# A two-layer sandwich block on eight cores: engine programs reordered, chunk 0 transposed by TensorE, weights loaded in quarters

**Profiler page.** How to read it: one execution, slowest core, us unless ns; L and a number is a source line. 1 busy time by engine, 2 the same in 40 slices (tenths; PEclk the granted TensorE clock), 3 DMA queues, 4 the chain that set the end, 5 groups by cost and what they waited for, 6 DMA issues and landing times.

```text
span 927.1 us, 11670 instructions; the slowest of 8 cores (923.1 to 927.1 us)
## 1 busy us (share of the span) xinstructions
PE 770.5 (83%) x3328; PEld 334.5 (36%) x3328; DVE 633.1 (68%) x926; ACT 560.8 (60%) x782; POOL 194.6 (21%) x429
## 2 busy tenths in 40 slices
PE   0069798989898999989778999799794958949894
PEld 0024343434343444434323434244341423424341
DVE  5037697896979896967996385865748667473724
ACT  3033959767886969687894747272653907445244
POOL 3000101010010103001023154061531606223224
PEclk9999999999999999999977888778897988979998
DMA  9975502509080444338949636344552435505012
GB/s 182 179 184 114 126 11 80 148 15 304 1 227 1 137 92 149 79 92 179 181 120 257 185 120 163 94 139 107 182 136 91 159 71 180 137 17 118 22 72 91
DMA packets 98927, 114.57 MB, mean 124 GB/s; under 512 B 70064, under 2 KB 74160, under 8 KB 98864
## 3 DMA queue, kind: packets, MB, share of 16 engines
q1 hardware_dynamic: 90528, 101.25, 39.4%
q0 software_dynamic: 8336, 12.58, 8.6%
HBM read 76.06 MB, written 33.55 MB: 118 GB/s over the span
## 4 chain that ended last, share of the span: by engine, by line
PE 25%; DVE 24%; issue 18%; POOL 10%; ACT 9%; DMA 7%; SPq 5%; DVEq 1%; POOLq 0%; ACTq 0%
PE PS L409 13%; PE PS L391 8%; DVE gb L785 7%; DMA ln1F<-ln 5%; POOL tmp L263 4%; PE PS L463 4%; POOL rs L263 3%; ACT junk L498 3%; SPq L191 3%; DVE dq L753 2%; DVE r L739 2%; SPq L181 2%; DVE ln L828 2%; DVE xc L834 2%; DMA qt<-y 2%
## 5 line engine op out<-in xcount | busy, mean ns | idle before, releaser
L463 PE MATMUL PS<-xc,w_a 128*128 128x512 bf16 x512 | 133.9, 431 | 62.0 <-DVE ob L879 53.4
L409 PE MATMUL PS<-w_c,hb 128*128 128x512 bf16 x512 | 118.7, 393 | 20.8 <-ACT xc L521 14.7
L391 PE MATMUL PS<-xc,w_a 128*128 128x512 bf16 x512 | 113.3, 382 | 5.7 <-ACT xc L521 5.7
L391 PE MATMUL PS<-xc,w_b 128*128 128x512 bf16 x512 | 111.8, 379 | 1.4 <-ACT r L506 1.4
L463 PEld LDWEIGHTS PS<-xc,w_a 128*128 128x128 bf16 x512 | 54.7, 108 | 141.2 <-issue 108.5
L397 PE MATMUL PS<-ln1F,diag 128*128 128x512 bf16 x256 | 59.3, 391 | 54.1 <-DMA ln1F<-ln 54.1
L521 ACT ACTIVATE xc<-PS,vecs_sb 128x512 bf16<-128x512 f32 x64 | 43.8, 684 | 83.0 <-PE PS L397 48.6
L745 DVE TENSOR_TENSOR_SCAN ub<-r,ub,lcol 128x512 f32<-128x512 bf16 x64 | 82.2, 1285 | 7.1 <-DVE r L739 1.2
L409 PEld LDWEIGHTS PS<-w_c,hb 128*128 128x128 bf16 x512 | 50.5, 100 | 89.1 <-issue 40.2
L274 POOL TENSOR_SCALAR tmp<-mv 128x2 f32<-128x2 f32 x16 | 8.0, 502 | 327.1 <-DVE mv L725 327.1
L785 DVE TENSOR_TENSOR_SCAN gb<-gb,hcar,tb 128x512 f32<-128x512 f32 x64 | 76.1, 1262 | 0.0
(11 more groups left out here) (109 smaller groups left out, 1175.8 us busy)
## 6 DMA issues: line engine op xcount, KB each, us to landing
xin<-x SPq DMA_DIRECT2D x44, 512.0 KB, 6.1
y<-ob SPq DMA_DIRECT2D x8, 2048.0 KB, 9.5
qt<-y SPq DMA_DIRECT2D x32, 512.0 KB, 5.5
y<-ob SPq DMA_DIRECT2D x32, 512.0 KB, 3.0
ub<-x SPq DMA_DIRECT2D x12, 512.0 KB, 5.0
gb<-x SPq DMA_DIRECT2D x8, 512.0 KB, 6.8
w_a<-wr POOLq DMA_DIRECT2D x2, 1024.0 KB, 20.2
w_b<-wi POOLq DMA_DIRECT2D x2, 1024.0 KB, 32.8
```

The lines of the kernel that those rows point to most:

```text
L391: mm = pe.matmul(bank(m), wsb[name][:, k, m * 128:(m + 1) * 128], xc[:, k, :], start=(k == 0), stop=(k == KC - 1))
L409: mm = pe.matmul(bank(j), act[:, k, s * 128:(s + 1) * 128], rhs(k)[:, half * 512:(half + 1) * 512], start=(k == 0), stop=(k == KC - 1))
L463: mm = pe.matmul(bank(m), wsb["fk"][:, k, m * 128:(m + 1) * 128], xk[:, k, :], start=(k == 0), stop=(k == KC - 1))
```

**Timings so far.**

| | before |
|---|---|
| time, median of 3 (lowest to highest) | 930.27 us (929.75 to 930.28) |
| span of the profiled execution, slowest core (all cores) | 927.1 us (923.1 to 927.1) |
| TensorE matmul busy, instructions | 770.5 us (83%), 3328 |
| VectorE busy | 633.1 us (68%) |
| ScalarE busy | 560.8 us (60%) |
| GpSimd busy | 194.6 us (21%) |
| mean granted TensorE clock, cores 0 to 5 / cores 6 and 7 | 0.938 to 0.947 / 0.925 and 0.927 |
| granted clock of core 7, 500 to 560 / 600 to 640 us | 0.81 / 0.78 |
| granted clock of core 5, 500 to 560 / 600 to 640 us | 0.97 / 1.00 |

**Reference program.**

```python
x = x + _layernorm(attn(_layernorm(x)))      # attn: gated linear recurrence
x = x + _layernorm(ffn(_layernorm(x)))

# attn, D = 1024
x_conv = causal_depthwise_conv(x, conv_weight, conv_bias)      # 4 taps
r_t = sigmoid(x_conv @ Wr_w.T + Wr_b);  i_t = sigmoid(x_conv @ Wi_w.T + Wi_b)
a_t = power(sigmoid(log_a), 8.0 * r_t)
b_t = sqrt(clip(1.0 - a_t * a_t, 1e-06, None)) * (i_t * x_conv)
log_A = clip(cumsum(log(clip(a_t, 1e-07)), axis=1), -80.0, None)
h = exp(log_A) * cumsum(b_t * exp(-log_A), axis=1)
return rmsnorm(h @ out_w.T, norm_w)

# ffn, x_prev = x shifted by one token
xr = mu_r * x + (1 - mu_r) * x_prev;  xk = mu_k * x + (1 - mu_k) * x_prev
return sigmoid(xr @ W_r.T) * (square(relu(xk @ W_k.T)) @ W_v.T)
```

**Patch.** The weights come in a layout prepared on the host, `wr` and `wi` in quarters. Chunk 0 is transposed by TensorE through PSUM and copied out by ScalarE, not by DMA. The 32 diagonal matrices are made by one VectorE instruction. The convolution of chunk c+1 is split around the first half of the output projection. `-log a` is folded into the clamp ahead of the scan, so that the exponentials take four feature blocks in one instruction. `norm3` moves from VectorE to ScalarE, and in the feed-forward layer it and its transposes run one chunk further ahead. `evict_v` takes 1024 columns instead of 512, and the first operation of `ln4_rstd` falls away. Stores of raw outputs go by tile, and the feed-forward programs of all engines are in a new order.

```diff
+            for n in range(4):
+                quarter(w_b, "wi", "w_wi", n)     # GpSimd; quarter(w_a, "wr", ...) ahead of it
...
+            def quarter(tile, name, sem, n):
+                lo, hi = n * 2 * D, (n + 1) * 2 * D
+                weight(tile[:, lo:hi], name, "%s%d" % (sem, n), lo, hi)
...
 # TensorE, start
-            transposed("tr1", 0)
+            for s in range(SUB):
+                on.wait_ge("ln1", s + 1)
+                for m in range(KC):
+                    mm = pe.transpose(tbank(s)[:, m * 128:(m + 1) * 128], ln1[:, s, m * 128:(m + 1) * 128],
+                                      ident[:, :])
+                mm.then_inc(S["pt"], 1)
...
 # TensorE, attention chunk
+                    for q in range(2):
+                        on.wait_ge("sgi", 8 * c + 2 * q + 2)
+                        conv(c + 1, q)
...
+                    token_pair(hb, ow, "po", 0, out_bank(c - 1, 0))
+                    on.wait_ge("sgi", 8 * c + 8)
+                    token_pair(hb, ow, "po", 1, out_bank(c - 1, 1))
+                    for q in range(2, 4):
+                        on.wait_ge("xc", n_xc(c + 1, 2 * (q - 2) + 1))
+                        conv(c + 1, q)
+                    on.wait_ge("oe", SUB * (c - 1) + 1)
+                    token_pair(hb, ow, "po", 2, out_bank(c - 1, 2))
...
 # ScalarE
+            def feature_major(s):
+                on.wait_ge("pt", s + 1)
+                a.activation(ln1F[:, :, HALO + s * 128:HALO + (s + 1) * 128],
+                             tbank(s).rearrange("p (m t) -> p m t", m=KC), AF.Copy, bias=0.0, scale=1.0
+                             ).then_inc(S["lnx"], 1)
...
-            def exp_s(c, m):
+            def exp_s(c, hf):
+                fs = slice(4 * hf, 4 * hf + 4)
+                a.activation(ub[:, fs, 1:CH + 1], r16[:, fs, :], AF.Exp, bias=0.0, scale=-2.0
+                             ).then_inc(S["es"], 1)
...
+            def norm3(c, s):
+                a.activation(n3[:, s, :], X[c % 3][:, s, :], AF.Identity, bias=nb3[:, i:i + 1],
+                             scale=rs3[:, i:i + 1]).then_inc(S["n3"], 1)
...
 # ScalarE, feed-forward
+            for c in range(2, NCH):
+                square_v(c - 1, 3)
+                norm4(c - 1, 1)
+                if c + 2 < NCH:
+                    square_o(c + 2, 0)
+                    square_o(c + 2, 1)
+                relu(c, 0)
+                norm4(c - 1, 2)
...
+                for s in range(SUB):
+                    sig_f(c, s)
...
+                square_v(c, 1)
+                if c + 2 < NCH:
+                    norm3(c + 2, 0)
+                    norm3(c + 2, 1)
+                square_v(c, 2)
+                norm4(c, 0)
...
 # VectorE, feed-forward
-                        for s in range(SUB):
-                            norm3(c + 1, s)
...
+            for c in range(2, NCH):
+                evict_v(c - 1, 3)
+                add_y(c - 1, 0)
+                if c < LAST:
+                    shift_diff(c + 1)
...
+                add_y(c - 1, 2)
+                square_k(c, 0)
+                if c < LAST:
+                    mix_k(c + 1)
+                add_y(c - 1, 3)
+                square_k(c, 1)
+                if c < LAST:
+                    mix_r(c + 1)
+                    halo_f(c + 1)
...
+                evict_v(c, 0)
+                evict_v(c, 1)
+                evict_v(c, 2)
```

More of the change, by code:

```diff
@@ L110, in build_nc @@
         ob = sb("ob", [128, SUB, D], F32)
-        qt = [sb("qt%d" % i, [128, D], F32) for i in range(SUB)]
+        qt = sb("qt", [128, SUB, D], F32)
         ln1 = sb("ln1", [128, SUB, D], BF16)
@@ L192, in transpose_t3, with load_q, store_y @@
                                            ).then_inc(S["tr3%d" % s], 16)
[L194 to L199, removed]
+            def load_q(c, s):
+                if c >= 1:
+                    on.wait_ge("x2", SUB * (c - 1) + s + 1)
+                if c == 2:
+                    on.wait_ge("sto%d" % s, 16 * NCH)
+                else:
+                    on.wait_ge("sto%d" % s, 16 * (c + 1))
+                sp.dma_start(qt[:, s, :], rows(y_h, c, s)).then_inc(S["lQ%d" % s], 16)
             def load_X(c, s):
                 sp.dma_start(X[c % 3][:, s, :], rows(x_h, c, s)).then_inc(S["lX%d%d" % (c % 3, s)], 16)
+            def store_y(c, s):
+                on.wait_ge("y", SUB * c + s + 1)
+                sp.dma_start(rows(y_h, c, s), ob[:, s, :]).then_inc(S["sty%d" % s], 16)
             sp.dma_start(vecs[:, :], vecs_h[:, :]).then_inc(S["vecs"], 16)
@@ L206, in sync_program @@
                 load_x(0, s)
[L207 to L212, removed]
-            for c in range(NCH):
[L214 to L218, removed]
-                    for s in range(SUB):
[L220 to L224, removed]
+            for s in range(SUB):
+                load_x(1, s)
+            for s in range(SUB):
+                transpose_t1(1, s)
+                load_x(2, s)
+            for c in range(NCH):
+                if c >= 2:
+                    store_o(c - 2, 2)
+                    store_o(c - 2, 3)
+                if c >= 1 and c < LAST:
+                    for s in range(SUB):
+                        transpose_t1(c + 1, s)
+                        if c + 2 < NCH:
+                            load_x(c + 2, s)
+                if c == 1:
+                    sp.dma_start(nw[:, :], bass.AP(normw_h, 0, [[0, 128], [1, D]])).then_inc(S["nwl"], 16)
+                if c == 3:
+                    for s in range(SUB):
+                        load_q(0, s)
+                if c == LAST - 1:
                     for s in range(SUB):
@@ L227, in sync_program @@
                         load_X(0, s)
-                if c == 6:
-                    load_q(1)
+                if c == LAST:
+                    for s in range(SUB):
+                        load_q(1, s)
+                    transpose_t3(0)
                 if c >= 1:
-                    store_o(c - 1)
+                    store_o(c - 1, 0)
+                    store_o(c - 1, 1)
+            store_o(LAST - 1, 2)
+            store_o(LAST - 1, 3)
             on.wait_ge("u", 2 * NCH)
@@ L237, in sync_program @@
                 load_X(2, s)
[L238 to L242, removed]
-                if c + 3 < NCH:
[L244 to L249, removed]
+            store_o(LAST, 0)
+            store_o(LAST, 1)
+            load_q(2, 0)
+            store_o(LAST, 2)
+            load_q(2, 1)
+            transpose_t3(1)
+            store_o(LAST, 3)
+            load_q(2, 2)
+            load_q(2, 3)
+            for c in range(1, NCH):
+                if c == 1:
+                    store_y(0, 0)
+                    load_X(3, 0)
+                    for s in range(SUB):
+                        load_q(3, s)
+                    for s in range(1, SUB):
+                        store_y(0, s)
+                        load_X(3, s)
+                    transpose_t3(2)
+                else:
+                    for s in range(SUB):
+                        store_y(c - 1, s)
+                        if c + 2 < NCH:
+                            load_X(c + 2, s)
+                if c + 3 < NCH:
+                    for s in range(SUB):
+                        load_q(c + 3, s)
+                if c + 2 < NCH:
+                    transpose_t3(c + 2)
+            for s in range(SUB):
+                store_y(LAST, s)
             for s in range(SUB):
@@ L392, in gate @@
                                    start=(k == 0), stop=(k == KC - 1))
                 mm.then_inc(S[sem], 1)
[L395 to L398, removed]
-                mm.then_inc(S["pc"], 1)
-            def transposed(name, c):
-                for s in range(SUB):
-                    on.wait_ge("%s%d" % (name, s), 16 * (c + 1))
@@ L420, in fv, with conv @@
-            def fv(k):
-                return fva[:, k, :] if k < 4 else fvb[:, k - 4, :]
-            on.wait_ge("a_set", 17)
-            on.wait_ge("v_set", 17)
-            transposed("tr1", 0)
-            for m in range(KC):
-                conv(m)
+            def conv(c, q):
+                for t in (2 * q, 2 * q + 1):
+                    for tap in range(4):
+                        n = t * 4 + tap
+                        mm = pe.matmul(bank(conv_bank(c, t)), fvd[:, n * 128:(n + 1) * 128],
+                                       ln1F[:, t, HALO - 3 + tap:HALO - 3 + tap + CH],
+                                       start=(tap == 0), stop=(tap == 3))
+                mm.then_inc(S["pc"], 1)
@@ new lines, in token_pair, with ow, fr @@
+            def token_pair(act, rhs, sem, s, b):
+                for half in range(2):
+                    for k in range(KC):
+                        mm = pe.matmul(bank(b + half), act[:, k, s * 128:(s + 1) * 128], rhs(k, half * 512),
+                                       start=(k == 0), stop=(k == KC - 1))
+                mm.then_inc(S[sem], 1)
+            def ow(k, lo):
```

(318 more changed lines are left out.)

611 lines of the change are left out of this document (234 added, 377 removed).

**Outcome.** Change in run time: -2.6%.

The changed kernel takes 909.15 us (median of four, 900.77 to 939.43) against 930.01 us before: ratio 0.9744, 95% interval 0.9696 to 0.9791 (the execution at 939.43 us, 4% above the fastest, is not in the ratio; its core 0 ended at 937.6 us, the others by 903.6 us, and nothing on record shows whether that was a disturbance or the kernel's own spread). It is faster, by a quarter of what was forecast, and outside the range. Before, the cores ended within 4 us of each other; now they end at 844.4 to 905.3 us in one execution. Which core is late changes from execution to execution: core 0 ended at 844.4 us in the profiled one and at 898.9 us in another.

What follows compares the result with a forecast made beforehand. TensorE was taken to bound most of the kernel, with gains at four places where it stands still: 930 - 25 - 12 - 7 - 48 = 838 us, range 808 to 876.

Steps and rivals of the forecast that it cites:

- The start: Kernel start: TensorE transposes chunk 0, removing the 54.1 us DMA wait; gates then wait for weights, so 25 us gained.
- The passage: Passage to the feed-forward layer: the 8.6 us wait for the first mix and its neighbours give 7 us.
- Attention: Attention chunks: the 14.7 us before the output projection, spent on evictions of the convolution, should mostly go: 12 us.
- Feed-forward: Feed-forward layer: of 65 us, including 53.4 us in eight waits, 48 us counted as gained with the norm a chunk ahead.
- The mechanism given: Feed-forward waits, nominally for V's eviction, really await the next chunk's mix behind norm, transpose and shift; 12.3 to 12.8 us in later chunks.
- The lowered clock that the forecast feared: Feed-forward layer: a lowered clock, 19.24 us for 64 matmuls, now costs directly where waits used to absorb it.
- The way to slower that was named: In-order ScalarE and GpSimd queues lengthen the last seven feed-forward chunks by some 8 us each, ending about 942 us; slower: 0.03.

**Why the prediction had the direction and missed the size.**

The forecast was 838 us, the sum of four gains; 909 us came. The stages, each from the start of one group of matmuls to that of another, on the slowest core of each kernel against the slowest of the kernel before (us, minus is a gain):

| stage | forecast | changed kernel | with the loads held behind the transposes |
|---|---|---|---|
| start, to the first gate of chunk 1 | -25 | +14.8 | -34.1 |
| attention, to the last chunk's second gate | -12 | -18.3 | -16.6 |
| passage, to the first `fk` | -7 | +25.0 | -1.3 |
| feed-forward chunks 0 and 1 | | +9.8 | -1.2 |
| chunks 2 to 6 | -48 (all chunks) | -50.9 | -48.6 |
| last chunk and tail | | -2.1 | -2.1 |
| sum | -92 | -21.8 | -103.9 |

**Main cause of the outcome.** The change is worth about 100 us without collisions, and gives back most of it in two places, where the DMA transposes of the next chunk share the DMA engines with weight loads. On the slowest core TensorE waits 46.5 us for the transposes of chunk 1, beside `ow`, and 46.2 us for the mixes of the first two feed-forward chunks, 37.9 us of them at once for the first mix, behind transposes that run beside `fv`, `fk` and `fr`. Holding `ow`, `fv`, `fk` and `fr` back until the transposes had landed, and nothing else, took the kernel from 909.15 to 823.63 us. Holding `ow` alone gave 880.91 us, and the wait for chunk 1 was gone on all cores.

**The start, the step that failed.** The prediction said that with chunk 0 transposed by TensorE the gates wait for weights, and counted 25 us gained. The gates of chunk 0 did not wait: they ran from 31.9 to 59.7 us. But TensorE was now at the convolution of chunk 1 at 60 us instead of 92.5 us, and the transposes of chunk 1 were still DMA transposes, issued from 37 us on, with `ow` issued at 42 us beside them. The prediction put the wait for these at nothing, without a reason; it was 46.5 us, and the stage lost 14.8 us instead of gaining 25. Transposes and weights do not share a queue, as the prediction had it, but stand in two queues on the same DMA engines. I moved one collision away and did not ask what the next transposes would meet. With the loads held the stage gained 34.1 us, so 25 was too little for it and the collision was the whole of the miss. On core 0 they got through (convolution at 62.7 us), on core 1 they did not (106.2 us).

**The passage, the same failure.** The prediction counted 7 us gained at the passage to the feed-forward layer, from the wait for the first mix and its neighbours, and so took the transposes there at their old cost. In the trace before, they already ran beside `fk` and took 18.3 us to issue, hidden while TensorE finished an output projection. In the changed kernel the norm stands behind the sigmoids of the last chunk, `fv` and `fk` go out ahead of the transposes (by 9.1 and 4.4 us on core 1), and the packets are longer; the issuing took 50 to 64 us on cores 1 to 5 and 25 to 35 us on the others. The passage lost 25.0 us on the slowest core. Even with the loads held it gained 1.3 us, not 7, since `fk` then came later.

**Packets or places.** With the weights in runs of 4 KB and nothing else altered the changed kernel took 867.67 us, so about half of what the collisions cost hangs on long packets (41 of the 85.5 us that holding the loads won). The other half does not: with these short packets every core still waited 15 to 25 us for the first mix, about what the changed kernel's own cores without a crawl waited (21.6 us on core 0, 12.3 on core 7; a crawl here means that single weight packets take over 5 us). Long runs alone in the kernel before took 933.58 us, once, against 929.17 us, so by themselves they do little and start no crawl. In these executions the crawl came only with long packets and something else of the change together. That needs neither the norm's new place nor that of `fv`: with both as before at the passage, and `ow` held, five of eight cores still waited 31 to 81 us. What it is, and what spares one core and not another, stays open.

**Attention** was mis-sized only. The forecast was that the waits for evictions ahead of the output projection would mostly go: 12 us. 18.3 us were gained, 51.2 to 48.4 us a chunk, with no such wait left but one of 1.2 us.

**Feed-forward** came near the forecast in size: 48 us foreseen for all eight chunks, 43.2 us gained on the slowest core and 51.9 us with the loads held. It is uneven: chunks 2 to 6 gained 50.9 us, and the first two, which have other orders, lost 9.8 (1.2 gained with the loads held). There `fk` still waits 9 us for an eviction and, on every core, 7 to 9 us for the second mix. From chunk 3 on a chunk takes some 42 us instead of 56.3, TensorE is busy 39.35 of the 40 us from 680 to 720 us at a granted clock of 1.00, and the first 64 matmuls, 15.66 to 16.50 us after a pause before, take 13.98 us. The mechanism given was that `fk` really waited for the next chunk's mix. VectorE's rows of the kernel before (core 7) show it one step off:

```profile
693.79 2.30 DVE L828 TENSOR_TENSOR ln<-ln1F 128x4096 bf16<-128x4096 bf16 x1 [10.56 <-DMA ln1F<-ln]
...
698.56 2.30 DVE L837 TENSOR_TENSOR xc<-xc,ln1F 128x4096 bf16<-128x4096 bf16 x1
...
710.56 0.68 DVE L879 SCALAR_TENSOR_TENSOR ob<-PS,w_c 128x512 f32<-128x512 f32 x1
```

The mix was done at 700.9 us and `fk` began at 711.4 us, with the first eviction of V, which stood in VectorE's program behind the chain of transposes, shift and mixes. So `fk` waited for the eviction, and the eviction for the chain. In the changed kernel the mix for the chunk at 768.27 us was done at 751.9 us, and `fk` did not wait. That the norm's new place did this is read from these rows; no run put the norm alone back. The lowered clock that the forecast feared, once the waits were gone, did not come: on core 1 granted clocks below 0.9 stand only in stretches with waits (0.59 from 450 to 500 us).

**The spread.** All eight cores do equal work, and the time is the slowest core's. A collision that costs 3 us on one core and 46 on another costs the kernel 46. The range, 808 to 876 us, allowed for no such race. The way to slower that was named, ScalarE and GpSimd making each late feed-forward chunk some 8 us longer, did not happen: these chunks became 14 us shorter.

**What to carry to other kernels.**

When a transfer on the critical path is taken away, look which transfer the faster engine meets next, and what is queued beside it at that time. Load what is needed late behind the transfers that are needed soon, by a wait on their landing: that cost 7 to 12 us of waiting for `fk` here and saved 85.5 us in all. When every core can lose a race, forecast the slowest of eight, not the typical one.

**What the runs showed of the hardware that I had not expected.**

- The queue of the transposes and that of the weights take turns packet by packet. In the kernel before, from 432 to 436 us, the trace of core 7 has 268 packets of transposes (256 bytes each) and 299 of weights (2 KB); with long runs in that kernel, core 5 has 46 and 44, the latter 16 KB and 1.65 us each on average. So long packets stretch the transposes beside them (issued in 18.3 and 36.4 us). The Trainium skill, "DMA: Bandwidth & Descriptors", section "Queues, rings and completion order", says that an engine goes round its queues a whole packet at a time; these counts agree.
- Beyond that there is a crawl. In the changed kernel (core 1) single 256-byte packets, 18 ns in the median, take up to 9.4 us beside `ow` and up to 3.7 us at the passage, where the kernel before has at most 0.12 us (core 7, 425 to 445 us); single weight packets take up to 27.7 us. The DMA engines show as 70% busy or more at 14 to 88 GB/s. Weight packets over 5 us occur on seven of its eight cores (14 to 30 each, none on core 0), and on no core of the kernel before, with or without long runs, nor with short runs or with all the loads held. With `ow` alone held they occur on seven cores, with the order of before at the passage as well on six. What starts it was not found.
- Four transposes of a chunk (1 MB) take 7 to 8 us from the first issue to the end of their last packet when the loads are held back, and 25 to 64 us to issue beside them in the changed kernel, by core.
